# A four-layer graph network on one core: single-row bias products made 128 rows deep, one bias given to VectorE, and four smaller reorderings

## The diff under test

- The bias products of both neighbour layers and the hops, and the one that places the last beta, take the identity and the row broadcast over 128 partitions in place of `ones[0:1]` and a one-partition row; the one-partition copies and their loads go.
- In the second attention layer (`k_ == 1`) the bias leaves TensorE, and VectorE adds it as it takes the product out of PSUM. In both `s_` stages transposes and products are parts of their own with two transposed buffers.
- In the sort the histogram uses four marked tiles instead of two, and the digits of the next pair are marked ahead of the running count.
- The own scores of the second and third attention layer are spread in the stage ahead (`fin_`) instead of the weight stage.
- In the last attention layer sums are stored (`keep`) ahead of the loads.

```diff
         rows = {k: sb("row_" + k, [P, D]) for k in (
             "L0_gnn_gamma", "L0_gnn_beta", "L1_gnn_gamma0", "L1_gnn_beta0", "L1_gnn_gamma1", "L1_gnn_beta1",
-            "L3_gnn_b2", "L3_gnn_gamma", "L3_gnn_beta", "L0_gnn_b_self")}
-        biases = {k: sb("bias_" + k, [1, TS, D]) for k in ("L1_gnn_b_l0", "L1_gnn_b_l1", "L3_gnn_beta")}
-        lastbeta = biases["L3_gnn_beta"]
+            "L3_gnn_b2", "L3_gnn_gamma", "L3_gnn_beta", "L0_gnn_b_self", "L1_gnn_b_l0", "L1_gnn_b_l1")}
         same = sb("same", [P, TP])
         lead = sb("lead", [P, TP])
...
 
-                for t in range(2):
+                for t in range(4):
                     part_(t, t)
-                with eng.Fori(1, EPP // 2 - 1) as i:
-                    part_(i * 2, 0)
-                    part_(i * 2 + 1, 1)
-                for t in range(EPP - 2, EPP):
-                    part_(t, t % 2)
+                with eng.Fori(1, EPP // 4 - 1) as i:
+                    for k in range(4):
+                        part_(i * 4 + k, k)
+                for t in range(EPP - 4, EPP):
+                    part_(t, t % 4)
...
                         if isinstance(t, int):
-                            wait(dve, s_hist, t - 1)
+                            wait(dve, s_hist, t - 3)
                         else:
-                            dve.wait_ge(s_hist, t - 1)
+                            dve.wait_ge(s_hist, t - 3)
...
                     def position(m, par):
                         if not ends(m):
-                            dve.wait_ge(s_run, m + 1)
-                            if not (isinstance(m, int) and m == 0):
-                                dve.wait_ge(s_look, m * 2)
-                            dve.wait_ge(s_cp, m + 1)
-                            v.tensor_tensor(run[:, 1 - par, :], run[:, par, :], psRun[par][:, 0:KH], ALU.add).then_inc(s_cp, 1)
+                            mark_digits(m + 1, 1 - par)
                         dve.wait_ge(s_row, m + 1)
                         if not begins(m):
                             dve.wait_ge(s_twc, m * 2 - 2)
                         v.scalar_tensor_tensor(twin[:, par, 0, :], psQ[par][:, 0:P], key[:, bass.ds(m * 2, 1)], more[:, :], ALU.is_equal, ALU.mult).then_inc(s_tw, 1)
                         v.scalar_tensor_tensor(twin[:, par, 1:3, :], psQ[par][:, 0:2 * P], key[:, bass.ds(m * 2 + 1, 1)], earlier[:, :, :], ALU.is_equal, ALU.mult).then_inc(s_tw, 1)
                         if not ends(m):
-                            mark_digits(m + 1, 1 - par)
+                            dve.wait_ge(s_run, m + 1)
+                            if not (isinstance(m, int) and m == 0):
+                                dve.wait_ge(s_look, m * 2)
...
                                     wait(pe, s_scaled, s.n * NQ + q + 1 - 2 * NQ)
-                                t.matmul(ps[:, :, :], ones[0:1, :], biases[f"L1_gnn_b_l{k_}"][0:1, :, :], start=True, stop=False)
+                                t.matmul(ps[:, :, :], ident[:, :], spread(rows[f"L1_gnn_b_l{k_}"], TS), start=True, stop=False)
                                 for j in range(TS):
...
                                 pe.wait_ge(s_ev, i * 2 + q + 1)
-                                t.matmul(psO[i % 2][q][:, :, :], ones[0:1, :], biases["L1_gnn_b_l1"][0:1, :, :], start=True, stop=False)
+                                t.matmul(psO[i % 2][q][:, :, :], ident[:, :], spread(rows["L1_gnn_b_l1"], TS), start=True, stop=False)
                                 for j in range(TS):
...
+        def cross_own(psX, s_xo, HH):
+
+            for l in range(2):
+                m = nc.tensor.matmul(psX[:, l * HH:(l + 1) * HH], mside[:, :], score(ownal, SIDE, l, HH), start=True, stop=True)
+            m.then_inc(s_xo, 1)
+
+        def spread_own(dve, ch, s_xo, psX, both, spreadb, es, HH):
+
+            v = nc.vector
+            A = slice(0, EPP)
+
+            def col(t, n):
+                return t.unsqueeze(2).to_broadcast([P, EPP, n])
+
+            for l in range(2):
+                bl = slice(l * HH, (l + 1) * HH)
+                ch.link(v.tensor_tensor(both[:, :, bl], score(ownal, A, l, HH), col(mainend[:, A], HH), ALU.mult))
+                ch.link(v.tensor_tensor(spreadb[:, :, bl], col(sidend[:, A], HH), score(ownal, slice(SIDE, SIDE + 1), l, HH).to_broadcast([P, EPP, HH]), ALU.mult))
+            ch.link(v.tensor_tensor(both[:, :, :], both[:, :, :], spreadb[:, :, :], ALU.add))
+            dve.wait_ge(s_xo, 1)
+            ch.link(v.scalar_tensor_tensor(both[:, EPP - 1, :], psX[:, 0:2 * HH], goes[:, EPP - 1:EPP], both[:, EPP - 1, :], ALU.mult, ALU.add))
+
+            for q in range(2 * HH):
+                at = ch.mark(v.tensor_tensor_scan(spreadb[:, ::-1, q], goes[:, ::-1], both[:, ::-1, q], 0.0, ALU.mult, ALU.add))
+            dve.wait_ge(ch.sem, at)
+            ch.link(v.tensor_tensor(es[:, :, :], spreadb[:, :, 0:HH], spreadb[:, :, HH:2 * HH], ALU.add))
+            ch.link(v.scalar_tensor_tensor(es[:, :, :], es[:, :, :], 0.2, es[:, :, :], ALU.mult, ALU.max))
         for k_ in range(3):
             pre = f"r{k_ + 6}_"
...
+                            spread_own(dve, Chain(dve, s_sp, 0), s_xo, psX, both, spreadb, es, HH)
...
-                        for l in range(2):
-                            m = nc.tensor.matmul(psX[:, l * HH:(l + 1) * HH], mside[:, :], score(ownal, SIDE, l), start=True, stop=True)
-                        m.then_inc(s_xo, 1)
+                        if k_ == 0:
+                            cross_own(psX, s_xo, HH)
...
+                        if k_ == 0:
+                            spread_own(dve, ch, s_xo, psX, both, spreadb, es, HH)
...
-                            pipelined(sp, [(load, 2), (load_x3, 1), (keep, 1)], TURNS)
+                            pipelined(sp, [(keep, 1), (load, 2), (load_x3, 1)], TURNS)
...
-                                    t.matmul(psU[s.par][q][:, :, :], ones[0:1, :], lastbeta[0:1, :, :], start=True, stop=False)
+                                    t.matmul(psU[s.par][q][:, :, :], ident[:, :], spread(rows["L3_gnn_beta"], TS), start=True, stop=False)
...
-                xT = sb(cpre + "xT", [P, TS * P], fp32, c)
+                xT = [sb(cpre + f"xT{i}", [P, TS * P], fp32, c) for i in range(2)]
                 tout = [sb(cpre + f"tout{i}", [P, TS, TW], fp32, c) for i in range(2)]
-                psT = pb(cpre + "psT", [P, TS * P], c)
+                psT = [pb(cpre + f"psT{i}", [P, TS * P], c) for i in range(2)]
                 psG = [pb(cpre + f"psG{i}", [P, 2, 512], c) for i in range(2)]
...
-                        def product(s):
-                            wait(pe, s_ev, s.n)
+                        def transposes(s):
+                            wait(pe, s_ev, free(s, 1))
                             pe.wait_ge(s_avg, s.n + 1)
                             pe.wait_ge(s_self, s.n + 1)
                             for j in range(TS):
-                                t.matmul(psT[:, j * P:(j + 1) * P], mean[s.par][:, j, :], ident[:, :], start=True, stop=False)
-                                m = t.matmul(psT[:, j * P:(j + 1) * P], z[s.par][:, j, :], ident[:, :], start=False, stop=True)
+                                t.matmul(psT[s.par][:, j * P:(j + 1) * P], mean[s.par][:, j, :], ident[:, :], start=True, stop=False)
+                                m = t.matmul(psT[s.par][:, j * P:(j + 1) * P], z[s.par][:, j, :], ident[:, :], start=False, stop=True)
                             m.then_inc(s_tr, 1)
+
+                        def product(s):
                             pe.wait_ge(s_ev, s.n + 1)
                             wait(pe, s_lin, free(s, 1))
                             for j in range(TS):
                                 ps = psG[s.par][:, j // 2, j % 2 * TW:(j % 2 + 1) * TW]
-                                if k_ == 1:
-                                    t.matmul(ps, ones[0:1, :], b2row[0:1, :], start=True, stop=False)
-                                m = t.matmul(ps, xT[:, j * P:(j + 1) * P], wgat[:, k_ + 1, :], start=k_ == 0, stop=True)
+                                m = t.matmul(ps, xT[s.par][:, j * P:(j + 1) * P], wgat[:, k_ + 1, :], start=True, stop=True)
                             m.then_inc(s_out, 1)
 
-                        pipelined(pe, [(carry, 1), (product, 0)])
+                        pipelined(pe, [(carry, 1), (transposes, 0), (product, -1)])
 
                     @block.scalar
                     def _(act):
                         sc = nc.scalar
 
-                        def product(s):
+                        def rectified(s):
                             act.wait_ge(s_tr, s.n + 1)
-                            wait(act, s_out, s.n)
-                            sc.activation(xT[:, :], psT[:, :], ACT.Relu, bias=gatbias[:, k_:k_ + 1]).then_inc(s_ev, 1)
+                            wait(act, s_out, free(s, 1))
+                            sc.activation(xT[s.par][:, :], psT[s.par][:, :], ACT.Relu, bias=gatbias[:, k_:k_ + 1]).then_inc(s_ev, 1)
+
```

(69 more changed lines are left out.)

## The program it belongs to

```python
edge_index = jnp.stack([src, dst])
x = _layernorm(x + _L0_gnn_ref(...))   # relational: per-relation W_rel on the sources, mean by target, W_self, ReLU, layer norm
x = _layernorm(x + _L1_gnn_ref(...))   # two neighbour-mean layers: agg @ W_l.T + b_l + x @ W_r.T, layer norm, ReLU
x = _layernorm(x + _L2_gnn_ref(...))   # three hops of a weighted sum by target
x = _layernorm(x + _L3_gnn_ref(...))   # three attention layers, then a layer norm

def _gat_conv(x, src, dst, W, a_src, a_dst, b, concat):
    h = (x @ W).reshape(N, H, C)
    al_s = jnp.einsum('nhc,hc->nh', h, a_src)
    al_d = jnp.einsum('nhc,hc->nh', h, a_dst)
    e = jax.nn.leaky_relu(al_s[src] + al_d[dst], NEG_SLOPE)
    m = jax.ops.segment_max(e, dst, num_segments=N)
    p = jnp.exp(e - m[dst])
    z = jax.ops.segment_sum(p, dst, num_segments=N)
    alpha = p / (z[dst] + 1e-16)
    msg = h[src] * alpha[:, :, None]
    out = jax.ops.segment_sum(msg, dst, num_segments=N)
    out = out.reshape(N, H * C) if concat else out.mean(axis=1)
    return out + b
```

## Where the time went without the edit

| | |
|---|---|
| median of 3 runs | 6718.01 us (6711.86 to 6722.97) |
| the profiled execution | 6724.06 us, span 6722.6 us |
| granted TensorE clock, mean | 0.751 |
| busy: TensorE, its weight load | 63%, 46% |
| busy: VectorE, ScalarE, GpSimd | 69%, 51%, 53% |

### One profiled run, no edit

One profiled execution on the slowest core, in us unless ns is written; L12 is line 12 of the kernel. 1 busy time (PEld: TensorE's weight loads), 2 busy tenths in 40 slices (PEclk: granted clock), 3 DMA queues, 4 the chain that ended last, 5 costly groups with the idle time before them and its releaser, 6 DMA issues. The chain is left out here.

```text
span 6722.6 us, 95015 instructions
## 1 busy us (share of the span) xinstructions
PE 4236.2 (63%) x20282; PEld 3060.3 (46%) x20282; DVE 4670.8 (69%) x15444; ACT 3415.1 (51%) x8351; POOL 3542.9 (53%) x3386
## 2 busy tenths in 40 slices
PE   5877888888589966655353441666967108991075
PEld 2344566666456644443232221556966106770021
DVE  7788688888877856656565664886467784337786
ACT  0122477777768855545554443775422551115565
POOL 4774466666467767766666774002710660006555
PEclk9999999999889976665555555888989555555566
DMA  6100132333255643435576665998955542225443
GB/s 229 32 0 0 51 97 94 98 100 100 84 171 195 201 134 118 124 112 163 147 164 153 190 193 172 334 337 300 332 197 184 189 161 77 84 81 184 149 152 118
DMA packets 434808, 1008.74 MB, mean 150 GB/s; under 512 B 107516, under 2 KB 112639, under 8 KB 434620
## 3 DMA queue, kind: packets, MB, share of 16 engines
q1 hardware_dynamic: 322100, 853.19, 36.4%
q0 software_dynamic: 107712, 151.92, 10.5%
q10 hardware_dynamic: 4808, 1.72, 0.1%
HBM read 519.97 MB, written 493.43 MB: 151 GB/s over the span
## 5 line engine op out<-in xcount | busy, mean ns | idle before, releaser
L541 POOL DMA_INDIRECT xrow<-T,gidx x588 | 617.0, 1049 | 734.3 <-POOLq L1913 504.4
L541 POOL DMA_INDIRECT r_X<-E,gidxb x392 | 411.4, 1049 | 161.9 <-issue 109.5
L1749 PE MATMUL r_psO<-bias_L_gnn_b_l,ones 1*128 1x512 f32 x200 | 207.1, 1137 | 421.7 <-ACT r_z L1787 421.7
L541 POOL DMA_INDIRECT r_s_cap<-GS,leadslot x2 | 2.0, 1000 | 840.6 <-DMA GS<-r_s_acc 840.6
L1002 PEld LDWEIGHTS psM<-wrel,eT 128*128 128x128 f32 x3136 | 389.2, 199 | 47.2 <-issue 47.2
L1002 PE MATMUL psM<-wrel,eT 128*128 128x128 f32 x3136 | 399.0, 283 | 0.0
L1448 PE MATMUL r_psO<-bias_L_gnn_b_l,ones 1*128 1x512 f32 x400 | 277.4, 779 | 188.8 <-ACT r_xT L1477 188.8
L989 PE MATMUL psX<-mask,X 128*128 128x512 f32 x784 | 370.8, 596 | 7.9 <-DMA X<-in_x_dram,srcidx 6.7
L2272 PE MATMUL r_w_psX<-ownal,mside 128*128 128x4 f32 (+1 forms) x12 | 3.0, 352 | 570.3 <-PEq L2152 566.3
L541 POOL DMA_INDIRECT X<-in_x_dram,srcidx x196 | 207.4, 1058 | 263.6 <-PE psX L989 218.3
L1452 PE MATMUL r_psO<-wsage,r_xT 128*128 128x128 f32 x1600 | 331.4, 327 | 0.0
(11 more groups left out here) (453 smaller groups left out, 15071.6 us busy)
## 6 DMA issues: line engine op xcount, KB each, us to landing
T<-r_lin_out SPq DMA_DIRECT2D x100, 544.0 KB
AS<-r_acc SPq DMA_DIRECT2D x147, 256.0 KB, 3.3
T<-n_tout SPq DMA_DIRECT2D x50, 544.0 KB, 3.8
r_lin_nodes<-T SPq DMA_DIRECT2D x50, 544.0 KB, 6.0
r_s_own<-T SPq DMA_DIRECT2D x100, 272.0 KB, 2.8
T<-r_s_tout SPq DMA_DIRECT2D x100, 272.0 KB, 2.1
r_fin_nodes<-T SPq DMA_DIRECT2D x50, 544.0 KB, 3.7
GS<-r_s_acc SPq DMA_DIRECT2D x98, 264.0 KB, 2.3
```

The source lines that it names most:

```text
L541: pool.indirect_dma_start(out=dst, out_offset=None, in_=table, in_offset=bass.IndirectOffsetOnAxis(ap=index, axis=0), bounds_check=last, o ...
L1749: t.matmul(psO[i % 2][q][:, :, :], ones[0:1, :], biases["L1_gnn_b_l1"][0:1, :, :], start=True, stop=False)
```

## Measured

The kernel now needs 2.5% less time.

| | before | changed |
|---|---|---|
| median, us | 6720.49 (6711.86 to 6741.19, 4 runs) | 6551.95 (6549.14 to 6555.17, 4 runs) |
| ratio | | 0.9745, 95% interval 0.9722 to 0.9768 |
| profiled span, mean clock | 6722.6 us, 0.751 | 6553.8 us, 0.785 |

The account below looks back on a forecast made before the run. The prediction gave each stage its own limit, such as VectorE in the sort and GpSimd's gathers in neighbour layers and hops. Its terms summed to about 400 us saved, giving 6320 us, between 6255 and 6400.

Parts of the forecast that it names:

- the second attention layer: Second attention layer's sums: VectorE takes the bias, 50 turns go from 515 us to 260 us; 250 us less expected.
- A turn of the second attention sums, forecast at 5.2 us: Second attention sums: VectorE sets the turn with 4.6 us of work, about 5.2 us a turn, 260 us in all.
- The lower figure that the forecast gave for a clock that stays at half, 160 us: Second attention sums: if the clock stays at 0.50, 24 passes take 7.0 us and only 160 us go.
- The first attention layer gains 10 us from two transposed buffers: First attention layer's sums: two transposed buffers bring 10 us.
- the clock rises where no single-row product runs: Second attention sums: the 250 us need TensorE's clock to rise from 0.50, as at lower activity without single-row products.
- Neighbour layers and hops follow GpSimd's gathers, 10 us at most: Neighbour layers and hops: GpSimd's gathers set the pace, so deeper bias products bring 10 us at most.
- The sort, forecast at 125 us: Sort: VectorE's waits of 89.6 us before the running count and 46.3 us in the histogram shrink; about 125 us go.
- The own scores: Own scores of attention move under the gathers of the stage ahead, where VectorE is idle: about 12 us.
- The last layer, forecast at a few us: Last attention layer: the earlier store of last sums brings a few us.
- The strongest rival: First neighbour layer: 128-row products draw the clock from 0.91 to 0.50, some 430 us, ending near 6750 us; slower: chance 0.02.

## Afterwards

### Why the prediction was right in direction and wrong in size

The forecast was 6320 us, between 6255 and 6400; the kernel takes 6552 us. Faster was right. The term that failed is the second attention layer, forecast at 250 us and measured at 24.

- **A turn of the second attention sums, forecast at 5.2 us, took 9.7.** The step took VectorE's own work in a turn (4.6 us) and a little more. That holds only where VectorE does not wait for TensorE in the same turn. TensorE's list put this turn's transposes ahead of the last turn's product, while VectorE's put the addition of that product at the end of the turn whose result the transposes need; so the two engines ran one after the other, and VectorE stood 254.5 us ahead of 50 additions. This is the main cause of the miss: with only the product moved ahead of the transposes, the stage fell from 461.9 to 214.6 us and the kernel took 6266.27 us, inside the forecast range. The lower figure that the forecast gave for a clock that stays at half, 160 us, was missed as well: the stage gained 24.2 us at a mean clock of 0.68, so a low clock alone does not account for it. The stage before the change was also taken too long, at 515 us from one window where the whole stage had 486.1 (and 24 passes at half clock come to 7.1 us from that window, not 7.0); 260 us would have been a gain of 226.
- **"The first attention layer gains 10 us from two transposed buffers" was wrong in sign.** It lost 65.3 us. The product is now taken out a turn later, but SyncE's list still had the store of that product (into the next layer's table) ahead of the store of the sums, and VectorE waited 66.9 us for the latter. With only the table's store one turn later, the stage fell from 292.6 to 192.4 us, 34.9 us under the 227.3 before the change. TensorE's order had a part here too: with only the product moved ahead of the transposes the stage fell to 258.5 us. With both orders put right the kernel takes 6194.82 us, 0.92 of the kernel before.
- **The condition "the clock rises where no single-row product runs" was right as a mechanism, but not enough by itself.** In the kernel before, the second attention sums had TensorE 92.62 us busy in 100 at 0.50, which is 1.2 GHz. Giving only this bias product 128 rows, with the passes, columns and order unchanged, brought 1.00, which is 2.4 GHz, in a window of 100 us (0.97 over the stage), and took the stage from 486.1 to 245.5 us. The Trainium skill ("TensorE: Matmul & The Clock Gate", Part 1) says that the gate follows how busy the engine has been recently; by busy time alone this trace differs, with 0.50 at 92.62 us and 1.00 at 82.51, and the measurement decides. In the changed kernel, which has no one-row product there, the clock reached only 0.67 in a window where the waits left TensorE 55.57 us busy in 100; with the product moved ahead of the transposes it was 1.00 at 74.71 us.
- **What was missed about that mechanism:** most of the gain did not need the bias on VectorE. The kernel before with only that product made deep takes 6470.58 us (one run), less than the whole change. With the bias on VectorE, the parts split and the product first, the stage takes 214.6 us instead of the 245.5 of the deep product alone; how the 31 us between them divide was not tried.
- **"Neighbour layers and hops follow GpSimd's gathers, 10 us at most" was mis-sized: 68 us,** of which 53.8 in the first two hops. The full GpSimd of 76.77 us in 100 was read in a neighbour layer and carried over to the hops. In a hop of the kernel before, GpSimd had 72.88 us, TensorE 60.02 and the clock was 0.54 (busy us of TensorE, its weight load, VectorE, ScalarE and GpSimd, then the clock); and over all hops VectorE waited 123.4 us for ScalarE, whose list interleaves edge rows with node work that waits for TensorE:

```profile
3000.00:3100.00 100.00, 60.02 (x176) 38.05 (x174) 65.00 (x230) 52.51 (x156) 72.88 (x70) 0.54 0.54 167
...
L1829 DVE SCALAR_TENSOR_TENSOR r_acc<-r_acc,sameb,r_X 128x128 f32<-128x128 f32 x588 | 207.4, 353 | 176.9 <-ACT r_X L1765 123.4 <-issue 5.8 <-DVE r_acc L1829 0.9
```

  With one-row products put back in the changed kernel's neighbour layers and hops, the first two hops returned from 280.2 and 282.9 us to 306.7 and 308.2, and that wait from 83.8 to 115.9 us. The first neighbour layer went from 549.2 to 575.9 us, 19 us above the kernel before, which stays open; the second did not get longer (557.6 and 553.7 us), so its gain of 6.6 us has no cause that a run shows.
- **The sort, forecast at 125 us, gave 118.7.** Both of its waits went, 89.6 to 1.7 us and 46.3 to 0.9. The difference is at its end: VectorE's work was done and it stood 12.45 us, while GpSimd's last gathers, which before were followed by 129.46 us without work, now ended after VectorE's (at 599.42 us). The timeline of the changed kernel shows the last of them, and the first work of the next stage on both engines:

```profile
598.42 1.00 POOL L536 DMA_INDIRECT gidx<-row_of_node,srcidx  x1 [0.30 <-issue]
...
607.66 0.99 POOL L937 IOTA place<- 128x1024 f32 x1 [8.23 <-POOLq L669]
607.75 0.91 DVE L1105 MEMSET acc<- 128x1024 f32 x1 [12.45 <-PEq L669]
```

- **The own scores were forecast at 12 us; the two stages that hold them gave 22.4,** but not all of it is theirs. The first gave 12.5 us, and with the scores unmoved it took 334.6 us in the kernel before and 337.7 with only the deep product, against 322.1 with them moved. The second gave 9.9 us, from 319.9 to 310.0, but the kernel before with only the deep product, where the scores are not moved, took 310.5 there: the last turns of the attention sums end in that stage, and in the kernel before VectorE waited 9.37 and 10.08 us ahead of the last two copies of their scores, with the deep product 5.11 and 4.50. With the scores moved and the product first the stage took 305.4 us, so about 5 us there is an estimate for the scores. They were not tried alone.
- **The last layer, forecast at a few us** for its store order, gave 4.0 with this order and a deep product; they were not tried apart.
- **The strongest rival, that deep products draw the clock down in the neighbour layer,** did not come about: the clock there went from 0.91 to 0.97 in a window of the first neighbour layer and the layer from 557.0 to 549.2 us. GpSimd's gathers, at 76.82 us in 100 after 76.77 before, may be what leaves little to gain; no run tried it.

So the gain of 168.5 us is 118.7 us of the sort, 53.8 of the hops by way of the clock, 14.4 of the neighbour layers, 24.2 left of the second attention sums, 22.4 of the stages with the scores and 4.0 of the last layer, less 65.3 us lost in the first attention sums; the rest is scatter.

### What to carry to other kernels

When a part is delayed by a turn, follow its result through every engine's list: what consumes it in the same turn (here VectorE's addition), and what stands behind its store (here the sums' store), must be delayed or reordered with it. Adding up busy times per engine gives a turn only after checking that no two engines each wait, within one turn, for what stands last in the other's list; here two one-line reorderings took the kernel from 6551.95 to 6194.82 us. And where a stage shows TensorE over 90% busy at half clock, look for products that use few rows, and try them 128 rows deep before moving their work to another engine: here that one edit took the stage from 486.1 to 245.5 us.

### What was not expected of the hardware

- A quarter of the passes being one row deep went with half clock: in the second attention sums 8 of 32 passes a turn were one row deep and the mean clock of the stage was 0.52; with these 8 made deep, at the same number of passes and of columns, it was 0.97, and the stage halved (486.1 to 245.5 us).
- The clock and the waits feed each other. With this turn's transposes ahead of the last turn's product TensorE was granted 0.67 in a window of the second attention sums, with the product first 1.00, and TensorE's own work in a turn fell from 5.4 to 3.2 us though no instruction of it changed.
